# Holding back the key and value weight loads until the token gathers are posted

**Trace summary.** The page is one execution under the profiler, slowest core; times in us unless marked ns, Lnnn a source line. Parts: engine busy times, 40 slices in busy tenths (PEclk is TensorE's granted clock), DMA queues, the critical chain, the costliest instruction groups (busy, mean ns, idle before and its releaser), DMA issues.

```text
span 126.1 us, 2218 instructions; the slowest of 8 cores (124.0 to 126.1 us)
## 1 busy us (share of the span) xinstructions
PE 117.1 (93%) x740; PEld 98.8 (78%) x740; DVE 104.0 (82%) x237; ACT 67.8 (54%) x199; POOL 62.3 (49%) x67
## 2 busy tenths in 40 slices
PE   6755999998999999998999999999999999999990
PEld 6642446885688888887988999999999999988870
DVE  1799167899989866999999779999999999999032
ACT  4010058998787979997964565444444244442010
POOL 3304780399999509993484251333444945531000
PEclk9997799999999999999999999999999999999999
DMA  3989997599999600699960000455554400000004
GB/s 73 106 103 381 385 213 187 148 198 278 309 316 285 230 6 0 203 286 246 346 261 3 0 0 5 130 166 170 170 169 169 160 35 0 0 0 5 0 0 166
DMA packets 5915, 18.63 MB, mean 148 GB/s; under 512 B 688, under 2 KB 1328, under 8 KB 5520
## 3 DMA queue, kind: packets, MB, share of 16 engines
q1 hardware_dynamic: 5136, 16.69, 44.7%
q0 software_dynamic: 480, 1.57, 5.1%
q10 hardware_dynamic: 288, 0.22, 0.9%
HBM read 17.96 MB, written 0.52 MB: 147 GB/s over the span
## 4 chain that ended last, share of the span: by engine, by line
PE 71%; DMA 7%; DVE 7%; POOL 5%; issue 4%; ACT 2%; SPq 1%; DVEq 0%; POOLq 0%
PE bank L997 47%; DMA wq_raw<-wq 7%; PE bank L1024 6%; PE bank L1141 4%; PE bank L1123 3%; PE bank L1014 3%; PE bank L1111 3%; POOL rstd L365 2%; DVE sm L901 2%; PE bank L1207 2%; POOL km L372 1%; POOL rope_S L399 1%; DVE xgTL L741 1%; PE bank L1065 1%; DVE pt L908 1%
## 5 line engine op out<-in xcount | busy, mean ns | idle before, releaser
L441 POOL TENSOR_TENSOR low<-full,high 128x512 fp32r<-128x512 f32 x16 | 21.0, 1314 | 30.0 <-ACT high L583 30.0
L583 ACT ACTIVATE high<-full 128x512 fp32r<-128x512 f32 x32 | 19.6, 630 | 22.4 <-DVE full L930 22.4
L935 DVE TENSOR_TENSOR low<-full,high 128x512 fp32r<-128x512 f32 x16 | 23.9, 1495 | 0.0
L997 PE MATMUL bank<-x1H,high 128*128 128x256 f32 x64 | 18.4, 288 | 0.0
L997 PE MATMUL bank<-x1H,low 128*128 128x256 f32 x64 | 18.0, 281 | 0.0
L997 PE MATMUL bank<-x1L,high 128*128 128x256 f32 x64 | 17.9, 280 | 0.0
L930 DVE SCALAR_TENSOR_TENSOR full<-int,s_up 128x512 f32<-128x512 int32 x16 | 16.4, 1028 | 0.0
L997 PEld LDWEIGHTS bank<-x1H,high 128*128 128x128 f32 x64 | 12.1, 189 | 1.0 <-POOL low L441 0.5
L997 PE MATMUL bank<-high,x2H 128*128 128x512 f32 x32 | 12.6, 395 | 0.0
L997 PE MATMUL bank<-high,x2L 128*128 128x512 f32 x32 | 12.6, 394 | 0.0
L997 PE MATMUL bank<-low,x2H 128*128 128x512 f32 x32 | 12.6, 394 | 0.0
(11 more groups left out here) (175 smaller groups left out, 276.8 us busy)
## 6 DMA issues: line engine op xcount, KB each, us to landing
int<-w_steps SPq DMA_DIRECT2D x16, 512.0 KB, 9.3
wkv_raw<-wkv SPq DMA_DIRECT2D x2, 512.0 KB, 10.0
upB_raw<-up_b SPq DMA_DIRECT2D x1, 1024.0 KB, 8.9
s_up<-s_up_in SPq DMA_DIRECT2D x1, 1024.0 KB, 12.2
wo_raw<-wo SPq DMA_DIRECT2D x1, 1024.0 KB, 7.0
xT_raw<-xT SPq DMA_DIRECT2D x2, 256.0 KB, 7.9
wq_raw<-wq SPq DMA_DIRECT2D x2, 256.0 KB, 9.3
wq_raw<-wq SPq DMA_DIRECT2D x1, 512.0 KB, 10.3
```

The lines of the kernel that those rows point to most:

```text
L441: nc.gpsimd.tensor_tensor(low_w, full_w, high_w.bitcast(F32), ALU.subtract).then_inc(low_up, 1)
L583: nc.scalar.activation(half_of(slots[j % SLOTS][HIGH], half), half_of(slots[j % SLOTS][FULL], half), ACT.Copy).then_inc(high, 1)
L935: nc.vector.tensor_tensor(low_w, full_w, high_w.bitcast(F32), ALU.subtract).then_inc(low_dn, 1)
L997: mm = nc.tensor.matmul(dst, w, m, start=(first and i == 0), stop=(last and i == len(pairs) - 1))
```

**Timings so far.**

- median of 3 runs: 127.75 us (lowest 127.68)
- profiled execution: own time: 127.89 us
- its span, slowest core (7): 126.1 us
- spans of cores 0 to 7: 124.8, 125.6, 125.9, 124.6, 124.5, 124.0, 124.0, 126.1 us
- mean granted clock of cores 0 to 7: 1.000, 0.986, 0.986, 1.000, 1.000, 0.999, 1.000, 0.986
- TensorE busy: 117.1 us (93%)
- the five matmuls of line 1014 ahead of the queries, core 7: 1.32 us, ended at 8.03 us
- first query matmul, core 7 and core 0: 10.90 and 9.08 us
- first token tile rounded on ScalarE (line 494), core 7 and core 0: 19.28 and 18.20 us
- landing of `wkv` after issue, core 7 and core 0: 10.0 and 11.6 us (median of two)

**Computes.**

```python
k = rope(rms(x @ Wk.T)); v = x @ Wv.T          # all batches
pos  = kv_lens[:, None] + arange(T)
blk  = take_along_axis(block_tables, pos // 16, axis=1)
k_blocks = k_blocks.at[blk, :, pos % 16, :].set(k)   # the same for v
k_all = k_blocks[block_tables]                       # the same for v
p = softmax(where(window_of_256, q @ k_all * SCALE, -inf))
a = (p @ v_all) @ Wo.T
out = x + relu(a @ w_up + b_up + lora) @ w_down + b_down + lora   # 4-bit weights
```

**Modification.** The SyncE queue waits for a count from GpSimd before each `wkv` half; GpSimd raises it with a small fill after each of the first two gathers. On VectorE the look-ups of tiles 2 and 3 and the index of the old rows move behind the first tile's last-writer search. TensorE gets four more matmuls without use ahead of the queries and two ahead of the turn of token tile 0.

```diff
             for i in range(2):
+                sp.wait_ge(posted, i + 1)
                 sp.dma_start(wkv_raw[:, 2 * i:2 * i + 2, :], wkv[:, 2 * i:2 * i + 2, :]).then_inc(wkv_in[i], 16)
...
                 gather(xg[:, t, :], x_rows, id_i[:, t:t + 1]).then_inc(xg_in[t], 16)
+                if t < 2:
+                    nc.gpsimd.memset(posting[:, t:t + 1], 0.0).then_inc(posted, 1)
...
-            for t in range(KT):
-                if t >= 2:
-                    until(blocks[t - 2])
-                blocks.append(then(look_up(t, slot_f[:, t:t + 1], own[:], blk[:, t:t + 1])))
+
+            def look_up_blocks(tiles):
+                for t in tiles:
+                    if t >= 2:
+                        until(blocks[t - 2])
+                    blocks.append(then(look_up(t, slot_f[:, t:t + 1], own[:], blk[:, t:t + 1])))
+
+            look_up_blocks(range(2))
...
-            until(blocks[-1])
-            nc.vector.scalar_tensor_tensor(out=old_i[:], ...).then_inc(old_idx, 1)
...
+            until(blocks[0])
             last_writers(range(1))
+            look_up_blocks(range(2, KT))
+            until(blocks[-1])
+            nc.vector.scalar_tensor_tensor(out=old_i[:], ...).then_inc(old_idx, 1)
             last_writers(range(1, KT))
...
-            keep_busy(kv_bank[0], 5)
+            keep_busy(kv_bank[0], 9)
...
             project_queries(0, range(KD - 1, KD))
+            keep_busy(kv_bank[0], 2)
             transpose_tokens(0)
```

More of the change, by code:

```diff
@@ L183, in build @@
         page_f, key_f, val = sp_("page_f", [P, 2]), sp_("key_f", [P, 2]), sp_("val", [P, 2])
-        base_f = sp_("base_f", [P, 1])
+        base_f, posting = sp_("base_f", [P, 1]), sp_("posting", [P, 2])
         slots_i, apart = sp_("slots_i", [P, NBLK], I32), sp_("apart", [P, P + B], I32)
@@ L212, in build @@
         step_in = [sem(f"step_in{j}") for j in range(HT)]
-        dve_step, consts, numbered, ident_ready = sem("dve_step"), sem("consts"), sem("numbered"), sem("ident_ready")
+        dve_step, consts, numbered, ident_ready, posted = sem("dve_step"), sem("consts"), sem("numbered"), sem("ident_ready"), sem("posted")
         key_ready, spread_ready, cand_ready, cand_out, old_idx, new_idx = [
@@ L695, in _ @@
             limits = then(nc.vector.tensor_scalar(high_f[:], off_f[:], -1.0, float(T - 1), ALU.mult, ALU.add))
-            until(blocks[-1])
-            nc.vector.scalar_tensor_tensor(out=old_i[:], in0=blk[:], scalar=float(PAGE), in1=off_f[:], op0=ALU.mult, op1=ALU.add).then_inc(old_idx, 1)
             dve.wait_ge(cand_out, 1)
@@ L726, in last_writers @@
                                                op0=ALU.max, op1=ALU.subtract).then_inc(new_idx, 1)
+            until(blocks[0])
             last_writers(range(1))
+            look_up_blocks(range(2, KT))
+            until(blocks[-1])
+            nc.vector.scalar_tensor_tensor(out=old_i[:], in0=blk[:], scalar=float(PAGE), in1=off_f[:], op0=ALU.mult, op1=ALU.add).then_inc(old_idx, 1)
             last_writers(range(1, KT))
```

**Effect.** New time over old: 1.046, so slower.

The changed kernel takes 133.55 us (median of four executions; lowest 133.38) against 127.72 us for the kernel before beside it: a ratio of 1.046, 95% interval 1.041 to 1.051. It is slower, where no change was the likeliest forecast. In some executions, of the kernel before as of the changed ones, the granted clock of some cores stays near 0.83; the ratios and intervals leave these out, the medians do not.

What follows compares the result with a forecast made beforehand. The second weight half was taken as the new limit, landing near 17.4 us, with tokens rounded near 18.1 us. The sum was 127.75 - 1.2, about 126.5 us, as core 7 joins the undisturbed cores; range 125.1 to 127.9 us.

Steps and rivals of the forecast that it cites:

- the first gather goes out some 0.8 us earlier and lands by about 15 us: First token gather on GpSimd: with look-ups moved away, posted near 9.5 us instead of 10.32, landed by about 15 us.
- four more warm matmuls keep TensorE's clock up through the queries: TensorE before the queries: matmuls of 0.26 us shorten core 7's idle stretch from 2.9 to about 1.8 us; full clock likelier.
- the two matmuls ahead of the token turn cost 0.5 us: TensorE before turning the first token tile: two added matmuls cost 0.5 us where the tokens already wait.
- the landing of the second weight half: Second key-value weight load: issued after the second gather, posted near 13.8 us, it takes 3.6 us and lands near 17.4 us.
- tokens would be rounded near 18.1 us, level with the better cores of before: ScalarE, after its first quarter (0.63 us): tokens rounded near 18.1 us, against 18.20 on core 0 and 19.28 on core 7.
- 1.2 us off core 7 are 1.2 us off the kernel: The sum: core 7, the slowest, gains 1.2 us and joins the undisturbed cores, so the kernel's 127.75 us falls by 1.2.
- The way to slower: Second weight half queued behind four gathers lands near 20 us; key projections start 1.5 us late everywhere, 129 us.

**Why the prediction was wrong.**

The forecast was about 126.5 us, from a first gather that lands earlier and a clock that stays up. The main cause of the measured outcome is the hold of the weight loads. With the two waits taken out and all else of the change kept, the kernel took 126.66 us, 0.7% less than before (interval 0.05% to 1.3%); with them it took 133.55 us, 4.6% more. That 126.66 us is near the forecast is no support for it, as the hold is missing there. Point by point:

- **That the first gather goes out some 0.8 us earlier and lands by about 15 us** held on most cores. On core 0 it was posted at 9.33 instead of 10.32 us and took 3.7 us; with the weights not held it took 7.1 us on the same core. On six cores it took 3.6 to 4.5 us and was in by 14.3 us, but on core 1 it took 7.5 us and landed at 17.0 us (core 5 shows no figure).
- **That four more warm matmuls keep TensorE's clock up through the queries**, which was forecast as "more often", is not shown. In the changed kernel the granted clock is 1.00 from 8.10 to 14.30 us on all cores, core 7 among them, where before it was 0.51 to 0.52 for 3.5 us. But it was so too with the two holds alone and the old five matmuls, and with the added four it fell to 0.50 in the queries on one core each of two other runs: core 5 where both halves waited for the first gather, core 1 where the later gathers were kept back.
- **That the two matmuls ahead of the token turn cost 0.5 us** did not come to bear: on core 0 of the changed kernel the tokens, turned at 16.20 us, then waited for ScalarE until after 20.37 us.
- **The step that failed is the landing of the second weight half: 3.6 us after its issue, near 17.4 us.** On the slowest core it took 8.17 us and landed at 22.4 us; on the eight cores its rounding began at 18.53 to 22.43 us. The 3.6 us came from the load of the masks on one core; on the eight cores of the kernel before that load took 3.1 to 5.1 us. SyncE posts it only when all six gathers of the core have landed, so its price is that of a core without gathers of its own. The held half runs beside gathers and behind the first half in its own queue: on the slowest core the two queues took 42.4% and 42.0% of the engines' time. It was mis-sized by 4.6 us there. With the last four gathers kept back until it was in, it still took 4.6 to 6.4 us on the eight cores, and its rounding began 1.2 us earlier in the mean, of the 4.0 us by which it is later than before the change. So these gathers explain a part, in the mean less than half. What makes up the rest is open.
- **That tokens would be rounded near 18.1 us, level with the better cores of before,** fell with it. ScalarE takes the third weight quarter ahead of the first token tile in its program, so the whole tile waits for the second half, and the first key matmul starts as late as 23.84 us in place of 20.18 us. A ScalarE order with the tokens ahead of that quarter was not tried.
- **That 1.2 us off core 7 are 1.2 us off the kernel** was a second slip, in the sum. Cores 1 and 2 had spans of 125.6 and 125.9 us against the 126.1 us of core 7, with a mean clock of 0.986 like it, and core 2 had its 0.50 behind the wait for its tokens (18.60 to 20.20 us) and not in the queries.
- **A term was left out: the clock after the new wait.** TensorE sat idle for about 7 us on the slowest core and then ran its key matmuls at 0.50. With 20 matmuls without use in that gap, and the weights as late as ever, the kernel took 131.5 us: about 1.7 us of the loss. The other part, about 5 us, is the late start. The Trainium skill tells in "TensorE: Matmul & The Clock Gate", section "HAM oscillation — how this bites in real kernels", how a wait for a DMA between groups of matmuls makes the next group start at the lower clock. The trace agrees, with 0.50 after the gap.
- **The way to slower was named: the second half, queued behind the gathers, lands near 20 us, for 129 us.** As a mechanism it came near, at too small a size: its 20 us for the landing was 22.4 on the slowest core, and it had no clock in it. Its 129 us is only 1% more than before; more than 2%, which came, was given 4 chances in 100.

Holding the second half alone costs as much as holding both: 133.2 us. With both released once the first gather was posted, the kernel took 131.3 us; the first half alone was not held in any run. What all three lose is the head start: in the kernel before, both halves were in the queue by 5 to 9 us, behind `wq`, and the engines went from one to the next without a pause (a DMA share of 0.91 to 1.07 from 8.10 to 14.30 us on core 7). That this head start is the whole of it is a reading and was not tested. With the second half alone held, that half took 4.0 and 4.1 us on cores 0 and 2, near the forecast, and 7.4 and 7.5 us on cores 1 and 3; why the cores differ, and whether they slow each other, is not shown. Why the engines move less while gathers and weights are mixed (131 to 153 GB/s from 16.00 to 20.20 us on the slowest core, against 423 GB/s at best before) is not shown by these runs.

**What to carry to other kernels.**

Take the price of a transfer from a stretch in which the same neighbours run, and from all cores, as the slowest sets the time: a load that is only posted once all gathers are in tells little of one that runs among them. Giving one transfer the engines ahead of another is a trade, so price what is held back by what the next engine in program order waits for, here ScalarE's third quarter ahead of the tokens. And when a forecast opens a gap of several microseconds on TensorE, add the slower clock behind it.

**What the hardware showed that was not expected.**

A gather of 256 KB took 3.7 us with no key and value weights queued ahead of it and 7.1 us with them (core 0), though 7.5 us without them on core 1. A weight half of 512 KB took 8.2 us among five gathers and 5.5 us with the last four gathers kept back (core 3; on core 2 6.3 and 5.8 us). Two queues with about equal shares of the engines' time (42.4% and 42.0%, core 3) moved 0.85 and 1.02 MB in the 9 us from 14 to 23 us, 1.87 MB in 9 us or 208 GB/s together, about half of the 423 GB/s that the kernel before reached from 10.80 to 12.70 us on core 7.
